# Indirect scatters of a mixture-of-experts stage: how many are under way at once

## The edit

The wait in front of each scatter is changed. Before, scatter `n` waited until move `n - 2` had landed. Now it waits until move `n - 1` has landed. The waits of the gathers and of those who read what the moves write stay as they are.

```diff
@@ -648,8 +648,8 @@
                 for t in range(GT):
                     for k in range(TOP_K):
                         n = MOVES * SCATTERS[GROUPS * f + r] + TOP_K * t + k
-                        if n >= MOVE_SEMS:
-                            pool.wait_ge(s_moved[n % MOVE_SEMS], 16 * (n // MOVE_SEMS))
+                        if n:
+                            pool.wait_ge(s_moved[(n - 1) % MOVE_SEMS], 16 * ((n - 1) // MOVE_SEMS + 1))
                         nc.gpsimd.indirect_dma_start(
                             out=sorted_x[r], out_offset=bass.IndirectOffsetOnAxis(ap=pos[r][:, k, t:t + 1], axis=0),
                             in_=xh_tile(r * GT + t), in_offset=None).then_inc(s_moved[n % MOVE_SEMS], 16)
```

## The computation

```python
gates = jax.nn.softmax(xf @ router_w, axis=-1)
top_v, top_i = jax.lax.top_k(gates, TOP_K)              # TOP_K = 2 of E_ROUTED = 14
masked = jnp.zeros_like(gates).at[jnp.arange(N)[:, None], top_i].set(top_v)
masked = masked / (masked.sum(axis=-1, keepdims=True) + EPS)
routed_out = jnp.einsum('end,ne->nd', routed, masked)   # routed: silu(rmsnorm(xf) @ W1) @ W2 of each expert
...
x = x + 0.5 * ffn(layernorm(x))
x = x + attn(layernorm(x))
x = x + 0.5 * ffn(layernorm(x))
```

## Baseline

| | before |
|---|---|
| median of 3 runs | 1146.37 us |
| the profiled execution's own time | 1144.19 us |
| its span, first to last instruction | 1142.5 us |
| mean granted clock of TensorE | 0.916 |
| busy: TensorE / VectorE / ScalarE / GpSimd | 965.6 / 772.4 / 500.7 / 370.3 us |
| scatters (line 653), 128 | 126.2 us busy, 986 ns mean |
| idle ahead of the scatters | 67.3 us, of which 46.4 us until a scatter had landed |
| gathers (line 667), 64 of group 0 and 64 of group 1 | 64.0 and 60.7 us busy |
| software queue of the indirect moves | 8192 packets, 16.79 MB |

### Profiler output for the unedited kernel

How to read it: one execution, slowest core, us unless ns; L and a number is a source line. 1 busy time by engine, 2 the same in 40 slices (tenths; PEclk the granted TensorE clock), 3 DMA queues, 4 the chain that set the end, 5 groups by cost and what they waited for, 6 DMA issues and landing times.

```text
span 1142.5 us, 22123 instructions
## 1 busy us (share of the span) xinstructions
PE 965.6 (85%) x6993; PEld 581.8 (51%) x6993; DVE 772.4 (68%) x1851; ACT 500.7 (44%) x825; POOL 370.3 (32%) x423
## 2 busy tenths in 40 slices
PE   3677997788889999899998999998999777997681
PEld 3557986553333444344444444443333556997551
DVE  6766766457777788586886767878681666766443
ACT  1123653330145556455555466654557222654230
POOL 5676646133501401005000031001101366645254
PEclk9798998896699999899999899999799868999896
DMA  9513554145120322101303012230000012655312
GB/s 294 174 47 107 176 145 122 40 114 121 39 47 1 100 63 51 37 3 52 98 23 77 3 49 70 44 86 3 3 1 3 1 45 74 179 143 147 93 54 63
DMA packets 84263, 85.39 MB, mean 75 GB/s; under 512 B 11732, under 2 KB 73444, under 8 KB 81700
## 3 DMA queue, kind: packets, MB, share of 16 engines
q1 hardware_dynamic: 50950, 55.28, 18.4%
q0 software_dynamic: 8192, 16.79, 5.0%
q10 hardware_dynamic: 25024, 12.06, 3.6%
HBM read 52.48 MB, written 37.45 MB: 79 GB/s over the span
## 4 chain that ended last, share of the span: by engine, by line
PE 48%; DMA 21%; issue 12%; DVE 10%; POOL 2%; DVEq 2%; ACT 2%; POOLq 2%; ACTq 0%; SPq 0%
PE banks L1578 10%; PE banks L1548 10%; DMA region_c<-sorted_y,pos 8%; PE banks L1561 8%; DMA region_a<-sorted_y,pos 8%; PE banks L1487 4%; PE banks L1474 4%; DMA sorted_x<-region_b,pos 3%; DVE nmax L1191 3%; PE banks L1551 2%; PE banks L1564 2%; ACT work L877 1%; PE banks L1376 1%; PE banks L1607 1%; PE banks L1614 1%
## 5 line engine op out<-in xcount | busy, mean ns | idle before, releaser
L877 ACT ACTIVATE work<-banks 128x1024 f32<-128x1024 f32 (+3 forms) x384 | 297.7, 812 | 275.6 <-PE banks L1564 204.9
L1191 DVE TENSOR_REDUCE nmax<-banks 128x1 f32<-128x512 f32 (+3 forms) x432 | 275.4, 667 | 63.3 <-PE banks L1548 34.4
L1548 PE MATMUL banks<-ks,qs 75*128 75x512 bf16 (+3 forms) x576 | 191.4, 361 | 30.9 <-DVE nmax L1191 17.3
L1078 DVE SCALAR_TENSOR_TENSOR work<-work,banks 128x512 f32<-128x512 f32 x156 | 106.7, 685 | 95.2 <-ACT work L758 63.7
L1578 PE MATMUL banks<-work,vaug 128*9 128x512 f32 (+3 forms) x1536 | 166.9, 508 | 0.0
L1561 PE MATMUL banks<-qs,ks 78*128 78x512 bf16 (+3 forms) x576 | 159.5, 339 | 2.9 <-ACT work L877 2.9
L1191 DVE TENSOR_REDUCE nmax_late_keys<-banks 128x1 f32<-128x384 f32 (+3 forms) x176 | 111.6, 642 | 63.3 <-PE banks L1551 57.4
L1548 PEld LDWEIGHTS banks<-ks,qs 75*128 75x128 bf16 x576 | 57.0, 101 | 187.7 <-DVE nmax L1191 94.3
L653 POOL DMA_INDIRECT sorted_x<-region_b,pos x128 | 126.2, 986 | 67.3 <-DMA sorted_x<-region_b,pos 46.4
L1487 PE MATMUL banks<-region_c,work 128*128 128x128 f32 x736 | 102.6, 284 | 31.6 <-DVE work L1078 31.6
L1487 PEld LDWEIGHTS banks<-region_c,work 128*128 128x128 f32 x736 | 93.3, 198 | 35.1 <-issue 33.4
(11 more groups left out here) (160 smaller groups left out, 1208.5 us busy)
## 6 DMA issues: line engine op xcount, KB each, us to landing
xld<-sorted_x SPq DMA_DIRECT2D x92, 128.0 KB
sorted_y<-ysb ACTq DMA_DIRECT2D x92, 128.0 KB
qs<-q_scr SPq DMA_DIRECT2D x36, 192.0 KB
ks<-k_scr SPq DMA_DIRECT2D x36, 192.0 KB
q_scr<-qp SPq DMA_DIRECT2D x20, 256.0 KB, 3.2
k_scr<-kp SPq DMA_DIRECT2D x12, 256.0 KB, 3.0
region_c<-q_scr SPq DMA_DIRECT2D x12, 192.0 KB
region_c<-k_scr SPq DMA_DIRECT2D x12, 192.0 KB
```

Of the source, the lines that this page charges most:

```text
L877: nc.scalar.activation(pT[s % 2][pair][:, :, 0:w], ps_s[pair][:, :, 0:w], ACT.Exp).then_inc(s_e, 1)
L1191: nc.vector.tensor_reduce(dst, ps_1[n % 2][:, 0:len(pieces) * w].rearrange("p (h j) -> p h j", j=w), axis=AXX, op=ALU.max, negate=True).th ...
L1548: last = mm(dst, qs[g][0:PASS1_ROWS, h, it * P:(it + 1) * P], ks[g][0:PASS1_ROWS, h, j0:j0 + w], start=True, stop=not diagonal)
```

## Timing with the edit

The kernel now needs 12.2% more time.

With the change the kernel takes 1287.99 us (median of 10 runs, 1280.92 to 1290.69) against 1147.62 us before (median of 10 runs on the same chip, 1141.7 to 1154.43): 1.1218 times as long, with a 95% interval of 1.1187 to 1.1249. The profiled execution has a span of 1285.6 us where it was 1142.5: 143.1 us more.

A forecast was written before the change was run, and what follows sets the result against it. The prediction took the kernel to be bound, where the change acts, by small indirect transfers GpSimd issues one by one. 1146 us plus 78 us for each of two stages made 1302 us; it predicted 1300 us, range 1265 to 1345 us.

The forecast's parts named there:

- Everything on the path: Both feed-forward stages: all scatter growth delays later work; pairs of the first group start about 40 us later.
- One link: End of each feed-forward stage: the last gathers start when the last pair is written (1087.11 us) and shift with it.
- The size of a step: Scatter strings: landing plus restart, likeliest 2.7 us, 3.0 beside pair transfers; 178 us a stage in place of 91.
- The floor: Scatter strings: the best case for one step, landing 2.23 plus restart 0.30, is 2.53 us.
- The slack: Between the 64th scatter and the first gathers: about 9 us to spare (1007 to 1015.85), used up in each stage.
- The sum: Whole kernel: 178 - 91 - 9 = 78 us a stage, 156 us for two, giving 1302 us.
- The strongest case for the other side: Scatters: a lone one lands almost as its issue ends; step near 1.27 us, time near 1146 us; within half a per cent 2%.

## Looking back

### Why the prediction was right

**The cause.** The kernel got 12.2% slower because each of the 128 scatters now exposes its landing. A lone scatter lands 2.23 us after the start of its issue, and the next starts 0.27 us later: a step of 2.50 us where it was 1.26 us (0.96 us of issue and 0.30 us to the next). Idle time in front of the scatters until another had landed rose from 46.4 to 211.2 us, and TensorE, which works on the sorted rows two tiles (a pair) at a time, had to wait 36 to 39 us for sorted rows ahead of each of the four groups of pairs. That the wait is the cause, and in proportion to how often it stands, was shown by putting it at every second scatter only: the first stage's string of 64 scatters grew by 37.7 us in place of 75.6, and the kernel took 1209.86 us, 58.7 us above the kernel before where the whole change is 140.4 us above.

**Everything on the path.** The prediction held that the pairs of the first group, and with them all that follows, start later by the whole growth of the first string. They start at 133.4 us in place of 96.6. With one scatter at a time in the first group alone the kernel took 1221.49 us (1.0609 times before), and its first pairs and first gathers came 35.7 and 34.8 us late; the wait for a stored pair ahead of the gathers stayed (9.67 us, 10.44 before). With it in the second group alone it took 1214.15 us (1.053 times). In the first stage each half alone moved the last gathers by 36.8 us and both together by 72.0.

One link was wrong for the first stage. The prediction had the last gathers of every stage start when the last pair is written. In the second stage they do (17.31 us of waiting for a stored pair before, 20.61 after). In the first stage GpSimd first has steps of attention to do, as the rows before show:

```profile
240.42 4.33 POOL L688 TENSOR_TENSOR vaug<-region_b,one 128x128 f32<-128x128 f32 x8 [28.48 <-ACT region_b L852]
244.92 1.03 POOL L667 DMA_INDIRECT region_c<-sorted_y,pos  x1 [0.16 <-issue]
```

The last gathers follow at once behind these steps, and the steps stand in GpSimd's program behind the first gathers. So the last gathers shifted all the same: 72.0 us, where the first gathers shifted 71.1. What ScalarE's result in front of the steps hangs on was not tested.

**The size of a step.** I took 2.7 us from one scatter to the next in a quiet stretch, at most 3.3 us, and 3.0 us beside the pairs' transfers, leaning on early landings of up to 3.76 us (3.3 does not even follow from that: 3.76 + 0.30 is 4.06). Measured were 2.50 us, and 2.78 us as the mean of 20 steps beside the pairs (131.99 to 187.59 us). The floor that I had written down, 2.23 + 0.30 = 2.53 us, was in fact the usual step; in those 20 steps the longest landing took 3.12 us. That term was mis-sized: 64 scatters take 168.8 us in the first stage and 170.2 in the second, from the first issue to the last landing (2.23 us taken for that), where I had summed 178. The prediction had the pairs' loads and stores share the queues with the scatters; on the page of the profile the indirect moves have a software queue of their own (16.79 MB, the size of 256 moves of 65,536 bytes). Why landings are longer beside the pairs was not tested.

**The slack.** The first gathers had stood waiting for a stored pair behind the last scatter, and I took 9 us of this slack away from the growth of each stage. In the second stage it was 9.7 us: the string grew by 79.7 us and the first gather came 70.1 us late against the stage's first scatter. In the first stage it was only 4.5 us (75.6 and 71.1 us). There the gathers wait on GpSimd itself as well. Its rows at that place, first of the kernel before, then of the kernel after:

```profile
140.70 0.35 POOL L712 MEMSET vaug<- 128x128 f32 x1
151.48 1.00 POOL L667 DMA_INDIRECT region_a<-sorted_y,pos  x1 [10.44 <-DMA sorted_y<-ysb]
...
215.10 0.96 POOL L653 DMA_INDIRECT sorted_x<-region_b,pos  x1 [1.55 <-DMA sorted_x<-region_b,pos]
216.06 0.34 POOL L712 MEMSET vaug<- 128x128 f32 x1
222.60 1.00 POOL L667 DMA_INDIRECT region_a<-sorted_y,pos  x1 [6.20 <-issue]
```

Between the last scatter and the first gather stands a memset, and 6.20 us pass behind it in which nothing that the profile shows is waited for. Before, this lay under the 10.44 us wait for a stored pair, and so looked like slack; only 10.44 - 6.20 = 4.24 us of it were to spare. What the 6.20 us are was not tested. The pairs had as little to spare: before, TensorE went from the first group's last pair to the second group's first one at 148.03 us without waiting for a scatter, and after the change that pair came at 219.47 us, 71.4 us late.

**The sum.** 78 us a stage were predicted, 71 us came; 1300 us in all, against 1288. The strings grew by 75.6 + 79.7 = 155.3 us where I had 174, and the slack came to 14.2 us where I had 18. The second error took back a small part of the first, which is luck; both are small beside the cost of the wait itself. The strongest case for the other side was that the 2.23 us from start to landing, seen with two scatters under way, are mostly time spent behind the neighbour. It fell: alone, a scatter lands after 2.23 us too.

**Why two under way had been enough to hide the landing, and just enough.** Two steps of GpSimd's own take 2 x 1.26 = 2.52 us; landing and restart take 2.23 + 0.27 = 2.50. With four moves under way the quiet step stayed at 1.26 us. Taking away one of two therefore exposes the whole difference, 2.50 - 1.26 = 1.24 us a scatter.

The Trainium skill, page "DMA: Bandwidth & Descriptors", section "Anatomy of one DMA — SWDGE (gpsimd) path", puts one DMA issued by GpSimd at a fixed 2.0 us of setup and completion plus bytes / 436e9 s; for the 65,536 bytes of a scatter that is an estimate of 2.15 us by that page. This case's trace agrees within 0.1 us (2.23). With half the rows in each scatter the step fell by 0.12 us, 0.07 us of it issue, where the page's term of bytes would take off 0.08 us (an estimate by it).

### What to carry to other kernels

For a string of small transfers compare two times: how long the issuer needs from one to the next, and how long one takes to land. Here a transfer had landed and the issuer had restarted after 2.50 us, and the issuer alone needed 1.26 us from one to the next. The first over the second, rounded up, is how many had to be under way in a quiet stretch: two. One fewer cost the difference at every transfer. Beside other traffic more paid: with four the kernel took 1114.26 us where it took 1151.19. Slack read as a wait for one producer may hide a second one that ends a little earlier, so look at what else the waiting engine has to do there.

### What the runs showed of the hardware

- A second wait in front of an indirect transfer was dear. With two waits, at every second scatter, GpSimd's sequencer showed a wait instruction of its own, and the issue came 0.72 us after it; with a single wait it came 0.27 us after the landing. This made 4.26 us in place of 3.76 for two scatters, and 1240.33 us (one run) in place of 1209.86 for the kernel.
- With four moves under way in place of two the kernel took 1114.26 us (0.9689 times the kernel before). The quiet scatters gained nothing; what got shorter were the stretches in which landings are longer than two steps, mainly the gathers, whose mean step on the path fell from between 1.54 and 1.97 us to between 1.25 and 1.60 us.
- Moving 64 rows in place of 128 shortened the issue of a scatter only from 0.96 to 0.89 us.
